# Two fused transformer layers: FP8 rounding in single batches, matmuls streamed while x loads, and the norm behind the FFN moved to ScalarE

## The edit

1. **Rounding.** The masked exponents go into a bfloat16 buffer, the clip at 448 is left out (the scale already keeps the largest value at 448), and the rounding is done in pieces: batch 0, batch 1, batches 2 and 3, batch 4 in the fill, and one each of 5, 6 and 7 in three of the steps. From batch 1 on, ScalarE multiplies by the scale (`scale_x`) and VectorE does the other four passes.
2. **Streaming.** 14 matmuls on a zeroed tile run on TensorE before the first transposes of x.
3. **Norm behind the FFN.** `ffn_end` moves from VectorE to ScalarE, as scale times x plus shift; GpSimd works out the shift, minus mean times inverse deviation, after the inverse deviation.
4. **Order.** The lists of `fill` and `step` are rearranged on all engines; the first comparison of the thresholds writes float32 into a tile of its own; `across` goes ahead of `inside` for the last attention batch, and nine more idle matmuls stand between two score blocks.

```diff
+        def quant_of(n):
+            return ((0, 1), (1, 2), (2, 4))[n] if n < 3 else (n + 1, n + 2)
+        def scaled_x(n):
+            b0, b1 = quant_of(n)
+            return gT[:, 0].rearrange("p h t -> p (h t)")[:, b0 * S:b1 * S].rearrange("p (c d) -> p c d", d=D)
+        def exps_x(n, k):
+            b0, b1 = quant_of(n)
+            return gT[:, 1].rearrange("p h t -> p (h t)").bitcast(BF16)[:, (k * B + b0) * S:(k * B + b1) * S].rearrange("p (c d) -> p c d", d=D)
         def xg(k):
...
+            def first_idle(n):
+                pe.wait_ge(warm_sb, 1)
+                for _ in range(n):
+                    nc.tensor.matmul(bank[6][:, 0:2 * P], warm[:, 0:P], warm[:], start=True, stop=True)
+                pe.wait_ge(cst_in, 16)
...
             def begin():
+                first_idle(14)
                 for k in range(B // 2):
                     x_transposes(k)
                 for k in range(B // 2):
                 state(b)
             def fill():
+                across(B - 1)
                 inside(B - 1)
-                across(B - 1)
...
                 turn_x2(0)
-                query_key(0)
-                idle(6)
                 pe.wait_ge(q8_sb, 2)
                 pe.wait_ge(f_rd, 1)
                 quantised(1, 7)
+                query_key(0)
+                idle(6)
                 value(0)
                 ffn(1, 7)
                 idle(9)
                 score(0, 0)
+                idle(9)
+                score(0, 1)
                 pe.wait_ge(vv_sb, 1)
                 turn_x2(1)
-                score(0, 1)
-                values(0, 0)
+                pe.wait_ge(q8_sb, 3)
                 pe.wait_ge(f_rd, 2)
                 quantised(2, 7)
                 query_key(1)
                 ffn(2, 7)
+                values(0, 0)
...
             def step(i):
                 back, front = i + 1 < B, i + 2 < B
                 up(mm, 4, bank_b(mm))
                 if front:
                     pe.wait_ge(vv_sb, bb + 1)
+                    pe.wait_ge(q8_sb, ff)
                     quantised(ff, 5)
                 values(i, 2)
...
                 nc.scalar.activation(wv[:], bank[7][:, 256:256 + H], ACT.Exp)
                 nc.scalar.activation(el[:], bank[7][:, 0:256].rearrange("p (g t) -> p g t", g=G2), ACT.Exp).then_inc(we_sb, 1)
+            def scale_x(n):
+                b0, b1 = quant_of(n)
+                act.wait_ge(scale_sb, 2)
+                act.wait_ge(qy_sb, n)
+                nc.scalar.activation(scaled_x(n), xa[:, b0 * C:b1 * C, :], ACT.Copy, scale=sx[:, 2:3]).then_inc(qy_sb, 1)
+            def ffn_end(ff):
+                act.wait_ge(shift_sb, ff + 1)
+                if ff:
+                    act.wait_ge(x2T_ps, ff)
+                    act.wait_ge(xo_sb, ff)
+                for c in range(C):
+                    ins = nc.scalar.activation(arA[:, c, :], qy[:, c, :], ACT.Identity, bias=ars[:, 3, c:c + 1], scale=ars[:, 1, c:c + 1])
+                ins.then_inc(x2_sb, 1)
             def take_gate(b):
                 act.wait_ge(og_ps, b + 1)
                 nc.scalar.activation(ogt[:], bank[6][:, :].rearrange("p (g t) -> p g t", g=G2), ACT.Tanh, scale=0.5)\
...
             def fill():
                 take_q8T(0, 7)
+                scale_x(1)
+                scale_x(2)
+                ffn_end(0)
+                scale_x(3)
                 take_x2T(0)
                 take_qk(0)
                 take_q8T(1, 7)
                 masks(0, 0)
-                exps(0, 0, 0)
                 for g in range(1, QG):
                     masks(0, g)
+                exps(0, 0, 0)
                 exps(0, 0, 1)
+                ffn_end(1)
...
             def step(i):
                 back, front = i + 1 < B, i + 2 < B
                 exps(i, 0, 0)
                 exps(i, 0, 1)
                 route_exp(mm)
-                tanh(mm, 0, bank_a(mm))
                 if back:
                     take_x2T(bb)
+                tanh(mm, 0, bank_a(mm))
                 exps(i, 1, 0)
                 tanh(mm, 1, bank_b(mm))
                 if back:
                 tanh(mm, 2, bank_a(mm))
                 exps(i, 2, 1)
                 take_spread(mm, 0, bank_b(mm))
+                if i + 3 < B:
+                    scale_x(i + 2)
                 take_spread(mm, 1, bank_b(mm))
+                if back:
+                    masks(bb, 0)
                 tanh(mm, 3, bank_a(mm))
                 tanh(mm, 4, bank_b(mm))
                 if front:
                     take_q8T(ff, 5)
-                if back:
-                    masks(bb, 0)
                 exps(i, 3, 0)
                 exps(i, 3, 1)
-                take_x3T(cc)
                 if back:
                     for g in range(1, QG):
                         masks(bb, g)
+                take_x3T(cc)
+                if front:
+                    ffn_end(ff)
             def drain():
                 one, two = B - 2, B - 1
...
             def inverse_ffn(ff):
                 gp.wait_ge(amv_sb, ff + 1)
+                nc.gpsimd.tensor_scalar(ars[:, 2], amv[:, :, 0], -1.0, None, ALU.mult)
                 rsqrt(amv[:, :, 1], ars[:, 0], ars[:, 1], Chain(gp, k_pa, ff, 1), ars_sb)
+                gp.wait_ge(ars_sb, ff + 1)
+                nc.gpsimd.tensor_tensor(ars[:, 3], ars[:, 2], ars[:, 1], ALU.mult).then_inc(shift_sb, 1)
             def inverse_attn(cc):
                 gp.wait_ge(cmv_sb, cc + 1)
...
             V = nc.vector
-            def quantize(ch, src, scale, y, m, dst):
-                ch(V.tensor_scalar(y, src, scale, FP8_MAX, ALU.mult, ALU.min))
-                ch(V.tensor_scalar(m.bitcast(U32), y.bitcast(U32), 0x7F800000, None, ALU.bitwise_and))
-                ch(V.tensor_scalar(m, m, 2.0 ** -6, 1.5 * 2.0 ** 20, ALU.max, ALU.mult))
-                ch(V.scalar_tensor_tensor(y, y, -FP8_MAX, m, ALU.max, ALU.add))
+            def rounded(ch, y, e, m, dst):
+                ch(V.tensor_scalar(e.bitcast(U16), y.bitcast(U16)[:, :, 1::2], 0x7F80, None, ALU.bitwise_and))
+                ch(V.tensor_scalar(m, e, 2.0 ** -6, 1.5 * 2.0 ** 20, ALU.max, ALU.mult))
+                ch(V.tensor_tensor(y, y, m, ALU.add))
                 return V.tensor_tensor(dst, y, m, ALU.subtract)
-            def scale_of(ch, s):
+            def scale_of(ch, s, index):
                 ch(V.tensor_scalar(s[:, 0:1], s[:, 1:2], 1e-12, None, ALU.max))
                 ch(V.reciprocal(s[:, 1:2], s[:, 0:1]))
-                ch(V.tensor_scalar(s[:, 2:3], s[:, 1:2], FP8_MAX, FP8_MAX, ALU.mult, ALU.min))
+                V.tensor_scalar(s[:, 2:3], s[:, 1:2], FP8_MAX, FP8_MAX, ALU.mult, ALU.min).then_inc(scale_sb, 1)
+                dve.wait_ge(scale_sb, index)
                 ch.link(V.reciprocal(s[:, 3:4], s[:, 2:3]))
...
             one = Chain(dve, dve_one, 0, 100)
+            V.memset(warm[:], 0.0).then_inc(warm_sb, 1)
...
-            def quant(n, b0, b1):
-                y, m = (gT[:, k].rearrange("p h t -> p (h t)")[:, 0:(b1 - b0) * S].rearrange("p (c d) -> p c d", d=D)
-                        for k in range(2))
-                ch = Chain(dve, k_q, n, 4)
-                quantize(ch, xa[:, b0 * C:b1 * C, :], sx[:, 2:3], y, m, q8[:, b0 * C:b1 * C, :]).then_inc(q8_sb, 1)
+            def quant(n):
+                b0, b1 = quant_of(n)
+                y, e, m = scaled_x(n), exps_x(n, 0), exps_x(n, 1)
+                ch = Chain(dve, k_q, n, 3)
+                if n == 0:
+                    V.tensor_scalar(y, xa[:, b0 * C:b1 * C, :], sx[:, 2:3], None, ALU.mult).then_inc(qy_sb, 1)
+                dve.wait_ge(qy_sb, n + 1)
+                rounded(ch, y, e, m, q8[:, b0 * C:b1 * C, :]).then_inc(q8_sb, 1)
                 ch.end()
             def means(r, bnb):
             def ffn_sum(ff):
                 dve.wait_ge(f_rd, ff + 1)
+                if ff:
+                    dve.wait_ge(x2_sb, ff)
                 return V.tensor_tensor(qy[:], fb[:], xa[:, ff * C:(ff + 1) * C, :], ALU.add)
-            def ffn_end(ff):
-                if ff:
-                    dve.wait_ge(x2T_ps, ff)
-                    dve.wait_ge(xo_sb, ff)
-                scaled(qy, amv, ars, ars_sb, ff, lambda c: arA[:, c:c + 1, :]).then_inc(x2_sb, 1)
...
             def fill():
                 gate_sum(B - 1, 0)
+                gate_sum(B - 1, 2)
                 gate_sum(B - 1, 1)
-                gate_sum(B - 1, 2)
                 gate_sum(B - 1, 3)
                 residual(B - 1)
                 means1(B - 1)
                 normal(B - 1)
                 largest(B - 1)
                 maximum()
-                quant(0, 0, 1)
+                quant(0)
                 input_scale()
                 take_ffn(0, 7)
                 sums0 = Chain(dve, k_a, 0, 2)
                 sums0.meet()
                 variances(amv, abn).then_inc(amv_sb, 1)
                 sums0.end()
-                ffn_end(0)
-                quant(1, 1, 4)
+                quant(1)
```

(151 more changed lines are left out.)

## The computation

```
x = layernorm(x + gated_linear_attention(x))   # layer 0, 8 heads, decaying state
x = layernorm(x + ffn_fp8(x))                  # below
x = layernorm(x + spiking_attention(x))        # q, k, v become counts 0..4 by thresholds, then softmax attention
x = layernorm(x + mixture_of_experts(x))       # 2 shared experts, 16 routed, best 2

def quant_fp8(x):                              # the maximum is taken over ALL of x
    amax = max(abs(x))
    scale = min(448 / max(amax, 1e-12), 448)
    return clip(x * scale, -448, 448).astype(float8_e4m3fn), 1 / scale

ffn_fp8(x) = bfloat16((x_fp8 @ w_fp8.T) * (x_scale * w_scale) + bias)
```

## Baseline

| what | value |
|---|---|
| median of three runs | 292.21 us (291.53 to 292.32) |
| the profiled execution | 292.15 us, span 290.4 us |
| busy: TensorE | 263.3 us (91%) |
| busy: VectorE | 216.1 us (74%) |
| busy: ScalarE | 177.6 us (61%) |
| busy: GpSimd | 110.6 us (38%) |
| chain of waits, TensorE's share | 71% |
| VectorE, two passes of the norm behind the FFN, one batch | 0.61 us |
| first transposes of x | start at 4.00 us |
| rounding of batch 0 | 123.40 to 125.31 us |

### One profiled run, no edit

The page is one execution under the profiler, slowest core; times in us unless marked ns, Lnnn a source line. Parts: engine busy times, 40 slices in busy tenths (PEclk is TensorE's granted clock), DMA queues, the critical chain, the costliest instruction groups (busy, mean ns, idle before and its releaser), DMA issues.

```text
span 290.4 us, 6795 instructions
## 1 busy us (share of the span) xinstructions
PE 263.3 (91%) x2473; PEld 170.0 (59%) x2473; DVE 216.1 (74%) x678; ACT 177.6 (61%) x335; POOL 110.6 (38%) x185
## 2 busy tenths in 40 slices
PE   2998999999999998767698899999999999999992
PEld 1574766767666684323344457667676766657772
DVE  0576674856748466569976999999999999857984
ACT  3785556445464553002789987978799787964340
POOL 5006082552816432110312234455435455431543
PEclk9999999999999999999689999999999999999999
DMA  6920000000000000000000000000000000000001
GB/s 175 370 85 2 1 20 21 0 20 3 18 20 2 18 3 2 0 0 0 2 1 2 1 2 2 18 2 2 20 0 21 3 18 2 1 20 1 0 20 36
DMA packets 7056, 6.84 MB, mean 24 GB/s; under 512 B 832, under 2 KB 5824, under 8 KB 7024
## 3 DMA queue, kind: packets, MB, share of 16 engines
q1 hardware_dynamic: 7024, 6.42, 7.1%
HBM read 5.37 MB, written 1.05 MB: 22 GB/s over the span
## 4 chain that ended last, share of the span: by engine, by line
PE 71%; DVE 14%; issue 5%; ACT 4%; POOL 3%; DMA 2%; SPq 0%; POOLq 0%; DVEq 0%; ACTq 0%
PE bank L517 9%; PE bank L360 9%; PE bank L455 8%; PE bank L542 6%; PE pair L393 4%; PE pair L440 3%; PE bank L416 3%; PE bank L329 3%; PE pair L397 3%; PE bank L347 3%; PE bank L483 2%; PE bank L315 2%; ACT ee L863 2%; PE bank L496 2%; PE bank L424 2%
## 5 line engine op out<-in xcount | busy, mean ns | idle before, releaser
L863 ACT ACTIVATE ee<-pair 128x1024 f32<-128x1024 f32 x64 | 63.4, 1025 | 2.7 <-PE pair L440 2.6
L455 PE MATMUL bank<-ee,va 128*32 128x256 f32 x512 | 35.2, 393 | 0.0
L517 PE MATMUL bank<-x3T,wup 128*128 128x256 f32 x128 | 34.6, 400 | 0.0
L360 PE MATMUL bank<-xT,amat 128*128 128x256 f32 x128 | 31.7, 385 | 0.2 <-ACT amat L803 0.2
L517 PEld LDWEIGHTS bank<-x3T,wup 128*128 128x128 f32 x128 | 22.2, 189 | 8.7 <-issue 6.7
L360 PEld LDWEIGHTS bank<-xT,amat 128*128 128x128 f32 x128 | 23.5, 190 | 5.9 <-issue 3.4
L1094 POOL TENSOR_TENSOR toT<-lpT,cst 32x1024 bf16<-32x1024 bf16 x14 | 26.5, 1910 | 1.3 <-PE pair L381 0.5
L1399 DVE TENSOR_TENSOR pp<-pair,dd 128x512 f32<-128x512 f32 x24 | 16.3, 681 | 13.9 <-PE pair L393 10.5
L830 ACT ACTIVATE gT<-bank 128x512 f32<-128x512 f32 x32 | 19.1, 598 | 11.1 <-PE bank L360 10.9
L1081 POOL TENSOR_SCALAR rstd<-mv 128x2 f32<-128x2 f32 x8 | 1.8, 225 | 52.4 <-DVE mv L1382 52.4
L455 PEld LDWEIGHTS bank<-ee,va 128*32 128x32 f32 x512 | 13.5, 111 | 13.1 <-issue 5.8
(11 more groups left out here) (230 smaller groups left out, 600.6 us busy)
## 6 DMA issues: line engine op xcount, KB each, us to landing
gT<-x_dram SPq DMA_DIRECT2D x4, 256.0 KB, 4.5
xs<-x_dram SPq DMA_DIRECT2D x8, 128.0 KB, 2.3
out_dram<-yo SPq DMA_DIRECT2D x7, 128.0 KB, 1.8
wup<-wup_dram SPq DMA_DIRECT2D x1, 640.0 KB, 6.3
wqT<-wqT_dram SPq DMA_DIRECT2D x1, 512.0 KB, 5.6
wkT<-wkT_dram SPq DMA_DIRECT2D x1, 512.0 KB, 6.4
wdn<-wdn_dram SPq DMA_DIRECT2D x1, 320.0 KB, 6.7
wqkvo<-wqkvo_dram SPq DMA_DIRECT2D x1, 256.0 KB, 5.7
```

The source lines that it names most:

```text
L360: ins = nc.tensor.matmul(bank[5 - r % 2][:, k * S:(k + 1) * S], amat[:, 2 * r + k, :], xT[:, b % 2, 0:S], start=True, stop=True)
L455: ins = nc.tensor.matmul(bank[4][32 * q:32 * q + 32, (g // 2) * S:(g // 2 + 1) * S], flat[:, first:first + 32], ee[:, g % 2, q, c, :], sta ...
L517: ins = nc.tensor.matmul(bank[bk][:, n * S:(n + 1) * S], wup[:, k, n, :], x3T[:, mm % 2, :], start=True, stop=True)
L863: nc.scalar.activation(ee[:, g % 2, 2 * half_:2 * half_ + 2].rearrange("p q c t -> p (q c t)"), pair[half_][:, :], ACT.Exp, scale=1.0 / (S ...
```

## A guess before measuring

VectorE's rounding was taken to set the pace between the first layer's attention and the steady steps, where TensorE is nearly full. 292.2 us less 5.5 us gained plus 3 us lost made 289.7 us, range 286.0 to 293.2 us.

## Timing with the edit

New time over old: 1.0233, so slower.

The changed kernel takes 298.35 us (median of four runs, 297.24 to 301.44) against 292.26 us: 1.0233 times the time before, 95% interval 1.0191 to 1.0275. It is slower by 6 us. The profiled execution took 298.01 us with a span of 296.2 us; before it was 290.4 us, so 5.8 us have to be found in the two traces.

The account below looks back on a forecast made before the run.

Parts of the forecast that it names:

- The fill gains 5 us: Between layer 0's attention and the steady steps: less VectorE rounding saves 4.5 us, the norm's passes and clock 0.5 us.
- A steady step loses 0.6 us: Five steady steps: exponentials wait for GpSimd's shift and ScalarE's norm, delaying the next score block; 0.6 us each, 3 us back.
- VectorE's rounding in the steps: Steady steps: VectorE also rounds one batch in three of them, counted within the 0.6 us a step.
- The start and the last attention batch give 0.5 us: Streaming matmuls at the start and the new order of the last attention batch: about 0.5 us gained together.
- The case for the other side: All five steps lose the whole 1.3 us, 6.5 us, and the fill gains only 4.5 us: 294.2 us; chance of slower 0.21.

## Afterwards

### Why the prediction was wrong

**Main cause.** The changed kernel is slower because the norm behind the FFN went to ScalarE, in front of the exponentials that the next step starts with, and waits there for a shift that GpSimd has yet to work out; the shorter rounding, which was to pay for it, gave nothing back. In the trace ScalarE stands idle for 1.34 us at that place and then spends 0.88 us on the norm; the exponentials begin 1.52 us after their first score block starts instead of 0.50 us, and TensorE's next score block waits for them. Each of the four steps that end with such a norm grew from 17.1 to 18.2 us, 4.5 us of the 5.8 us that the profiled execution lost, and the entry into the first step lost 0.5 us. Of the 1.13 us a step, 0.85 us lie at this place: from the first score block to the expert product behind the second TensorE took 3.81 us instead of 2.96 us. With the norm put back on VectorE and all else kept this was 2.96 us again, and the kernel took 294.16 us instead of 298.35 us. With ScalarE left in charge but without the wait for the shift (a constant added instead) it was 3.17 us, a step took 17.6 us and the kernel 293.36 us. The norm moved alone, in the kernel before, made it 4.45 us, which is all that a step lost there (1.48 us), and the kernel took 309.42 us. The other 0.28 us a step come later in it and do not belong to the norm: with the norm back on VectorE 0.25 us of them were still there.

**The fill gains 5 us: failed.** This step was the largest miss. It read from VectorE's full stretch that VectorE set the pace between the attention and the steps, and took the time that its rounding saved for time off the path (4.5 us, and 0.5 us for the norm's passes and the clock). The rounding did shrink (5.1 us for batches 1 to 4, 4.8 us forecast, against 9.3 us for seven batches). But the fill took 47.41 us against 47.23 us. VectorE waited 4.99 us for q and k right after its shorter rounding: these come out of batch 0's norm, a projection on TensorE and a copy on ScalarE, and no link of that chain is rounding. The test on the kernel before is plain: with batches 5 to 7 not rounded at all it took 292.30 us, ratio 1.0014 (0.9995 to 1.0032). The last rounding piece fell from 5.13 to 2.33 us, VectorE's wait behind it grew from 1.53 to 3.48 us, and only 0.8 us came off the fill. VectorE was full before because its rounding lay in the gap that it would otherwise have waited through. Already the trace before showed it: batch 0's q and k were copied by 133.08 us and the first large piece ended at 134.21 us, so about 1 us was to be had there, not 4.2 us; and behind the last piece VectorE waited for batch 1's q and k already.

**What the fill lost.** The moved norm made batch 0's chain longer by 0.9 us (from TensorE's transposes of the rounded batch 0 to those behind the norm: 4.70 us before, 5.59 us after), and from 145 us on ScalarE is busy for 18.45 of 19 us. With the norm on VectorE the fill took 45.89 us, and without the wait for the shift 45.08 us: 1.3 to 2.2 us of the forecast gain were there in the new order. The clock rose from 0.70 to 1.00 between 137 and 145 us, where idle matmuls were added; but it was 1.00 there too in the kernel before with shorter exponentials and no matmul added, so it is not shown that they raised it. It fell to 0.64 between 132.3 and 137 us in this execution. The changed kernel without the stream has the same list there and kept 1.00: the projection behind that norm took 1.13 instead of 1.82 us and the fill 46.55 us. So the list does not always bring this drop, and some 0.9 us of the 47.41 us go with it.

**A steady step loses 0.6 us: right mechanism, too small.** The wait was foreseen with its parts: negation, power, product, two passes, then exponentials, then the next score block. The raw delay was forecast at 1.3 us and the slack at 0.2 us, but 0.6 us were counted, with only the remark that the sums might come earlier. They came 0.3 us sooner behind the FFN's product (2.50 us instead of 2.83 us). The exponentials began 1.02 us later; less the slack that makes 0.8 us, and 0.85 us were lost at this place. The 0.28 us that the rest of the change costs a step were not in the sum. The two ScalarE passes take 0.88 us, not 0.6 us. The Trainium skill, ScalarE: Activation LUTs, What ACT_TABLE_LOAD costs, gives 280 ns plus 0.833 ns per element for an activation with a per-partition bias, 93 ns more for a second per-partition operand and 93 ns of overlap between two in a row; for two of 128 elements that makes an estimate of 0.87 us, and the trace agrees with 0.88 us.

**VectorE's rounding in the steps: right, but hidden.** Behind the longer ScalarE chain it shows nothing: the step without a rounding takes 18.18 us, those with one 18.23 us. With the norm back on VectorE it comes to light: 17.87 us with a rounding, 17.35 us without, and TensorE waits 0.47 us for VectorE's transposed attention output. The remaining 0.25 us against 17.10 us belong to the rest of the change; to which part was not tried.

**The start and the last attention batch give 0.5 us: half of it came.** From the last batch's third score product to its output projection the time fell from 5.21 to 4.93 us, in every profiled execution of the new order: 0.3 us. The stream shows no gain: that score product started at 111.97 to 112.74 us in the executions without the 14 matmuls, and at 112.17 to 112.69 us in those with them. This scatter hides the 0.3 us; in the trace of the change the output projection came 0.4 us later than before.

**The sum.** 289.7 us were forecast and 298.01 us taken by the profiled execution (298.35 us the median), 8.3 us apart. 5.2 us of that are the gain in the fill that did not come, 2.2 us are loss in the steps and their entry beyond the 3 us counted, and 0.9 us are the start, forecast at 0.5 us less and 0.4 us later in the trace. The case for the other side, 294.2 us, counted the steps at 6.5 us, but it too kept 4.5 us of gain in the fill.

### What to carry to other kernels

A fully busy engine does not set the pace if its work only fills a gap that it would otherwise wait through: look at what the next dependent instruction waits for once that work is gone, and take the smaller of the two. On an engine that runs its list in order, the place of an instruction can count more than its length; a norm of 0.88 us with a wait in front of it delays everything behind it, and a helper engine's latency becomes the owner's idle time. When several parts of a change hide behind one another, undo the slowest alone: the next one then shows.

### What was not expected of the hardware

GpSimd's tiny operations on two columns took 1.5 to 2.4 times as long beside VectorE's 512-wide rounding passes as beside its 256-wide ones. Timeline after, the same chain beside 256-wide passes and beside 512-wide ones:

```profile
128.80 0.25 POOL L1203 TENSOR_SCALAR ars<-amv 128x2 f32<-128x2 f32 x1 [7.66 <-DVE amv L1490]
...
129.42 0.76 POOL L1130 TENSOR_TENSOR ars<-ars,half 128x2 f32<-128x2 f32 x1
...
130.26 0.20 POOL L1206 TENSOR_TENSOR ars<-ars 128x2 f32<-128x2 f32 x1
...
139.69 0.59 POOL L1203 TENSOR_SCALAR ars<-amv 128x2 f32<-128x2 f32 x1 [7.52 <-DVE amv L1490]
...
140.73 1.13 POOL L1130 TENSOR_TENSOR ars<-ars,half 128x2 f32<-128x2 f32 x1
...
141.94 0.47 POOL L1206 TENSOR_TENSOR ars<-ars 128x2 f32<-128x2 f32 x1
```

From the first start to ScalarE's norm it is 1.69 us the first time (130.49) and 2.76 us the second (142.45). The Trainium skill, SBUF — State Buffer, Who interferes with whom, says that a VectorE operation with two SBUF inputs contends with a GpSimd operation that reads SBUF, that one in a two-port mode contends with GpSimd too, and that whichever issues first then holds the shared ports for its whole instruction. The trace agrees for the second negation, which ends at 140.28 us, where the 512-wide mask pass that began at 139.82 us ended at 140.24 us. Moving work to GpSimd beside VectorE's rounding thus made the moved norm later still.
